# Adding expert outputs of batches 0 to 5 by accumulating transfers from GpSimd's queue

## The diff under test

For batches 0 to 5 GpSimd issues transfers that add `expert_out` straight onto `x_all` (`accum_op=ALU.add`): first the six of the first half, once all scatters have landed and the feed-forward sums of these batches are done, and then the six of the second half, each behind the first half of its batch. GpSimd's pair additions and VectorE's additions for these batches are gone. SyncE loads only the halves of batches 6 and 7, and stores batches 0 to 5 each when its second accumulating transfer has landed, after it has issued the loads of batch 7. Batches 6 and 7 are still added on VectorE.

```diff
--- before.py
+++ after.py
@@ -198,7 +198,6 @@
         yc = [t_.rearrange("p (c d) -> p c d", d=D)
               for t_ in (aT_all[:, :], xn_rows[:, :, :].rearrange("p c w -> p (c w)")[:, 0:NT * D])]
 
-        PAIRS = range(2, 6)
         UP_BANKS = ((5, 7, 6, 7), (6, 7, 6, 7))
         LISTS = 2 * NT + 2 * NE
 
@@ -296,20 +295,18 @@
             for q in range(4):
                 sp.wait_ge(back_dma[q], 16 * ((NM - q // 2 + 1) // 2))
             sp.wait_ge(s("x1_ready"), 2 * MID + 2)
-            for b in range(NBATCH - 1):
-                for k in range(2):
-                    load_y(k, b)
-
-            def store(b):
-                sp.wait_ge(s("sum_done"), b + 1)
-                sp.dma_start(out_v[:, b], x_all[:, b * TPB:(b + 1) * TPB, :]).then_inc(s("out_dma"), 16)
-            for b in range(2):
-                store(b)
+            for k in range(2):
+                load_y(k, MID)
+
             sp.wait_ge(s("x1_ready"), NG)
             for k in range(2):
                 load_y(k, NBATCH - 1)
-            for b in range(2, NBATCH - 1):
-                store(b)
+            for b in range(NBATCH - 1):
+                if b < MID:
+                    sp.wait_ge(y_in[1][b], 16)
+                else:
+                    sp.wait_ge(s("sum_done"), 1)
+                sp.dma_start(out_v[:, b], x_all[:, b * TPB:(b + 1) * TPB, :]).then_inc(s("out_dma"), 16)
             for h in range(2):
                 sp.wait_ge(s("res_done"), NG - 1 + h)
                 c = (NG - 2 + h) * GT
@@ -408,13 +405,16 @@
                         yo[:, n % RY, t, :], None, bounds_check=2 * TOKENS - 1, oob_is_err=False)\
                         .then_inc(back_dma[q], 16)
 
-            def sum_y(b):
-                for k in range(2):
-                    pool.wait_ge(y_in[k][b], 16)
-                y0 = yc[0][:, b * TPB:(b + 1) * TPB, :]
-                g.tensor_tensor(y0, y0, yc[1][:, b * TPB:(b + 1) * TPB, :], ALU.add).then_inc(s("pair_done"), 1)
-            for b in PAIRS:
-                sum_y(b)
+
+            for q in range(4):
+                pool.wait_ge(back_dma[q], 16 * ((NM - q // 2 + 1) // 2))
+            pool.wait_ge(s("res_done"), 2 * MID)
+            for k in range(2):
+                for b in range(MID):
+                    if k == 1:
+                        pool.wait_ge(y_in[0][b], 16)
+                    g.dma_start(x_all[:, b * TPB:(b + 1) * TPB, :], ye_v[k, :, b], accum_op=ALU.add)\
+                        .then_inc(y_in[k][b], 16)
 
         @block.scalar
         def _(act):
@@ -926,10 +926,6 @@
             def add_y(b, after):
                 dve.wait_ge(*after)
                 xb = x_all[:, b * TPB:(b + 1) * TPB, :]
-                if b in PAIRS:
-                    dve.wait_ge(s("pair_done"), b - PAIRS[0] + 1)
-                    v.tensor_tensor(xb, xb, yc[0][:, b * TPB:(b + 1) * TPB, :], ALU.add).then_inc(s("sum_done"), 1)
-                    return
                 halves[0] += 1
                 dve.wait_ge(y_in[0][b], 16)
                 v.tensor_tensor(xb, xb, yc[0][:, b * TPB:(b + 1) * TPB, :], ALU.add).then_inc(s("half_sum"), 1)
@@ -944,15 +940,12 @@
                     for h in range(2):
                         divide(b + 1, h)
                 if b == NBATCH - 1:
-                    for y in range(2, b):
-                        add_y(y, (s("res_done"), 2 * y + 2))
+                    add_y(MID, (s("res_done"), 2 * MID + 2))
                     add_y(b, (s("x1_added"), b + 1))
-                    dve.wait_ge(s("sum_done"), NBATCH)
+                    dve.wait_ge(s("sum_done"), 2)
                 if ff:
                     add_ff(b, 0)
                 if b == MID:
-                    for y in range(2):
-                        add_y(y, (s("res_done"), 2 * y + 2))
                     for q in range(4):
                         dve.wait_ge(back_dma[q], 16 * ((NM - q // 2 + 1) // 2))
                 if proj:
```

## What the kernel has to compute

```python
def _L0_attn_ref(src, ...):
    attn_out = _linear_attention(_layer_norm(src, g1, be1), qkv_w, qkv_b, out_w, out_b)
    x = src + attn_out
    h = gelu(_layer_norm(x, g2, be2) @ w1 + b1)
    return x + h @ w2 + b2

def _L0_ffn_ref(x, gate_w, dense_1_w, dense_1_b, dense_2_w, dense_2_b):
    weights, sel = top_k(xf @ gate_w, k=2)
    weights = softmax(weights)
    h = swiglu(einsum('ecd,td->tec', dense_1_w, xf) + dense_1_b)
    y = einsum('edf,tef->ted', dense_2_w, h) + dense_2_b
    return einsum('tkd,tk->td', take_along_axis(y, sel), weights)

xn = _layernorm(x)
x = x + _L0_attn_ref(xn, ...) + _L0_ffn_ref(xn, ...)
```

## Where the time went without the edit

| what | value |
|---|---|
| time, median of 3 runs | 545.25 us (545.17 to 545.71) |
| time of the profiled execution | 544.08 us |
| span of the profiled execution | 542.0 us |
| busy: PE, DVE, ACT, POOL | 470.5, 409.0, 327.3, 346.7 us |
| mean ns of one `x_all` addition of 128x1024 on DVE (lines 931, 935) | 1218 |
| last DVE addition of the feed-forward, line 874 | begins at 538.89 us, takes 0.69 us |

### One profiled run, no edit

The page is one execution under the profiler, slowest core; times in us unless marked ns, Lnnn a source line. Parts: engine busy times, 40 slices in busy tenths (PEclk is TensorE's granted clock), DMA queues, the critical chain, the costliest instruction groups (busy, mean ns, idle before and its releaser), DMA issues. The chain is left out here.

```text
span 542.0 us, 11727 instructions
## 1 busy us (share of the span) xinstructions
PE 470.5 (87%) x3581; PEld 428.8 (79%) x3581; DVE 409.0 (75%) x1040; ACT 327.3 (60%) x734; POOL 346.7 (64%) x334
## 2 busy tenths in 40 slices
PE   2766656899999999999579999999999999999666
PEld 2566445788888888888479998999999999998545
DVE  6996899778585858575757777787877877773985
ACT  1888433638383838384557776777777777764221
POOL 8453047777767777777417676778777776773510
PEclk9989878899999999999879999999999999999969
DMA  7300001111111111111167877777687777743954
GB/s 267 115 2 0 1 21 57 50 57 53 56 45 51 52 56 50 57 52 56 58 208 190 244 200 211 222 224 223 191 258 200 239 219 230 226 118 139 390 223 181
DMA packets 46695, 74.42 MB, mean 137 GB/s; under 512 B 9341, under 2 KB 28809, under 8 KB 46634
## 3 DMA queue, kind: packets, MB, share of 16 engines
q1 hardware_dynamic: 37482, 55.53, 34.1%
q0 software_dynamic: 9152, 18.15, 9.7%
HBM read 51.17 MB, written 23.39 MB: 138 GB/s over the span
## 5 line engine op out<-in xcount | busy, mean ns | idle before, releaser
L378 POOL DMA_INDIRECT expert_rows<-xn_rows,slot_u x128 | 127.7, 997 | 65.4 <-issue 37.8
L993 DVE TENSOR_TENSOR w_split<-ew_ring,w_split 128x512 fp32r<-128x512 f32 x71 | 49.3, 694 | 46.6 <-ACT w_split L563 46.5
L1277 PE MATMUL banks<-w_ring,hs 128*128 128x128 f32 x568 | 82.9, 282 | 0.5 <-DVE hs L1006 0.5
L406 POOL DMA_INDIRECT expert_out<-bb,eq x48 | 55.6, 1159 | 33.8 <-ACT bb L580 17.7
L1277 PEld LDWEIGHTS banks<-w_ring,hs 128*128 128x128 f32 x568 | 75.3, 193 | 1.6 <-DVE hs L1006 0.7
L1253 PE MATMUL banks<-xT_p,w_split 128*128 128x256 f32 x426 | 69.0, 298 | 6.4 <-DVE xT_p L987 6.4
L1263 PE MATMUL banks<-xT_p,w_split 128*128 128x256 f32 x426 | 71.5, 296 | 0.0
L406 POOL DMA_INDIRECT expert_out<-bb,ek x48 | 55.6, 1159 | 15.2 <-issue 12.8
L406 POOL DMA_INDIRECT expert_out<-bb,x x46 | 52.0, 1130 | 17.3 <-issue 12.0
L1253 PEld LDWEIGHTS banks<-xT_p,w_split 128*128 128x128 f32 x426 | 56.1, 193 | 8.0 <-DVE w_split L993 6.7
L1263 PEld LDWEIGHTS banks<-xT_p,w_split 128*128 128x128 f32 x426 | 61.6, 194 | 0.0
(11 more groups left out here) (214 smaller groups left out, 955.6 us busy)
## 6 DMA issues: line engine op xcount, KB each, us to landing
ew_ring<-in_ew SPq DMA_DIRECT2D x71, 256.0 KB
w_ring<-in_ew2g SPq DMA_DIRECT2D x71, 129.0 KB
x_all<-in_src SPq DMA_DIRECT2D x8, 512.0 KB, 4.4
aT_all<-expert_out SPq DMA_DIRECT2D x8, 512.0 KB, 10.0
xn_rows<-expert_out SPq DMA_DIRECT2D x8, 512.0 KB, 10.6
out<-x_all SPq DMA_DIRECT2D x7, 512.0 KB, 2.9
eq<-expert_rows SPq DMA_DIRECT2D x24, 132.0 KB
ek<-expert_rows SPq DMA_DIRECT2D x24, 132.0 KB
```

Of the source, the lines that this page charges most:

```text
L378: g.indirect_dma_start(xs, bass.IndirectOffsetOnAxis(ap=index, axis=0), src, None)\
L406: g.indirect_dma_start(ye, bass.IndirectOffsetOnAxis(ap=xg[n % RX][:, t, D:D + 1].bitcast(U32), axis=0), yo[:, n % RY, t, :], None, bounds ...
L993: v.tensor_tensor(w1_split[:, n % RS, 1, :], ew_ring[:, n % RW, :], w1_split[:, n % RS, 0, :], ALU.subtract).then_inc(s("w1_low"), 1)
L1277: mm(banks[:, 6 + n % 2, t * D:(t + 1) * D], hs[:, n % 2, c * MT + t * P:c * MT + (t + 1) * P], w2_ring[:, u, c * D:(c + 1) * D], start=(c ...
```

## On the chip

Change in run time: +0.56%.

| | before | after |
|---|---|---|
| time, median | 545.25 us (544.09 to 545.81) | 548.41 us (547.48 to 548.96) |
| ratio, 95% interval | | 1.0056 [1.0039, 1.0073] |
| time of the profiled execution | 544.08 us | 548.58 us |
| span of the profiled execution | 542.0 us | 546.6 us |
| last VectorE instruction ends | 539.58 us | 531.39 us |

The account below looks back on a forecast made before the run. The transfers, not TensorE, were to set the end: 495.2 + 31 + 14 gives 540 us, about 3 for gaps and last store, 3.25 from span to time: near 546.5 us, range 536.5 to 560; computation alone near 537.4.

Parts of the forecast that it names:

- The three slow VectorE instructions lose 6.4 us: In batch 7's second normalization, three tiny VectorE instructions of 2.3 us, held up by GpSimd's pair additions, lose 6.4 us.
- VectorE's additions give 1.44 us more: Four VectorE additions for batches 2 to 5 ahead of batch 7's: only TensorE's 1.44 us wait goes.
- An accumulating transfer costs twice a copy, about 31 us: Twelve 512 KB transfers behind the scatters: reading the destination doubles plain copies' 15 us to about 31 us.
- The transfers start at 495.2 us; loads and stores need 14 us, gaps and the last store 3 us: Behind the scatters, landed 495.2 us: batch 6 and 7 loads plus stores 14 us, dependent-transfer gaps and last store 3 us.
- The time stands 3.25 us above the span: At the kernel's end: the kernel time is 3.25 us longer than the span, giving near 546.5 us.
- the prediction's sum: End of the span: 495.2 + 31 + 14 gives 540 us, plus about 3 for gaps and the last store.
- The other side: Accumulating costs at most one and a half copies, transfers end by 534 us, hidden; kernel about 537.5 us (faster: 0.41).

## Review

### Why the prediction was right

The main cause of the slowdown: adding 6.29 MB onto the sums took the transfer engines 31.6 us, where loading the same bytes had taken 14.8 us. With the adding turned into plain copies on the same queue (which leaves sums out), and nothing else changed, the kernel took 537.3 us instead of 548.4. The computation did end 8.2 us sooner, but the span now ends 15.2 us behind it, with the last store (546.6 against 531.4 us). The mechanism was forecast; that the time rose at all rested on a price that was a guess, the chances stood near even (0.50 for slower, 0.41 for faster), and the stated range, 536.5 to 560 us, held the time of plain copies too. So the direction was in part luck.

- *The three slow VectorE instructions lose 6.4 us.* Right. They take 0.17 us each after the change. With GpSimd's pair additions alone cut to 8 columns, the path from batch 7's attention to the last sum became 6.36 us shorter, although the transfer engines were as full as before. The Trainium skill, SBUF — State Buffer, section "Who interferes with whom", says that a VectorE instruction with two SBUF inputs contends with a GpSimd instruction that reads SBUF, that the port pair they share is an exclusive lock, and that the order of issue decides which of the two is blocked. The trace agrees for the first of the three, an addition of two SBUF operands: it began at 508.77 us, 0.09 us behind the pair addition, and ended at 511.06, when that one (to 511.03) was over. The other two, which read one tile each, were held in the same way: they began 0.07 and 0.09 us behind a pair addition and took 2.3 us each, to its end.
- *VectorE's additions give 1.44 us more.* Right by the traces: TensorE's wait of 1.44 us for VectorE is gone, and the path lost 7.93 us in all, 1.57 more than by the pair additions. Four additions of 1.2 us vanished from VectorE's queue just ahead of the last batch, and most of their time had been hidden behind TensorE's work. No run took these additions away by themselves.
- *An accumulating transfer costs twice a copy, about 31 us.* Right, though a guess: 31.6 us, 2.0 times the copies of the same sizes on the same queue (15.6 us). That the destination's read is what doubles it was argued, not shown; the runs show the price alone. The Trainium skill, Collectives: The Full Stack, section "The bandwidth ceiling: the fold count and why AG ≠ RS ≠ AR", puts the halved rate of a reducing transfer between cores down to its two source reads, at a measured ratio of 1.93. The 2.0 here is near that ratio, but no run here separates the reads.
- *The transfers start at 495.2 us; loads and stores need 14 us, gaps and the last store 3 us.* Too early and too small; these are the terms that were mis-sized. The first accumulating transfer was issued at 496.94 us, 1.7 us later. From there to the end of the span, 546.6 us, passed 49.7 us; less the 31.6 us of adding, 18.1 us are left for loads, stores and gaps, where the prediction had 17. The loads and stores alone held the engines for 17.1 us (27.2% of 63 us), as they are 6.29 MB and not 5.8, and each MB took 2.7 us instead of 2.4. With 0.6 us more for the adding itself these two make the 3.4 us by which the span ended later than the 543.2 us of the prediction's sum.
- *The time stands 3.25 us above the span.* Too large: in the profiled execution it is 2.0 us. The prediction had set a median against the span of another execution; in that execution alone the distance had been 2.1 us. This gave back part of the miss, so that 546.5 us stood against 548.41 measured.

The other side, accumulating at one and a half times a copy's price or less with the transfers hidden behind the computation, did not come about. The run with plain copies shows what a copy's price would have brought, 537.3 us. At one and a half times (an estimate from the measured terms: 496.94 + 23.4 + 18.1) the span would have ended near 538.4 us, behind the computation's 531.4; so the time forecast for that side, 537.5 us, was too short for its upper bound.

### What to carry to other kernels

Before work is handed from an engine to accumulating transfers, add up the transfer engines' time in that stretch at twice the price of a copy, and compare it with where the computation ends: full engines at half the rate can cost more than the freed instructions give. Look at which tiny instructions of the critical path last as long as a neighbour on GpSimd; taking away that neighbour made the path to the last sum 6.4 us shorter here, and it doesn't need the accumulating transfers. (The run that showed it left the sums out; a kernel that does them elsewhere has to pay for them there.) Once the transfer engines are full, letting stores start sooner helps little: with the accumulating transfers in an order that let the first store start 8.4 us sooner, the end came no sooner.

### What the runs showed of the hardware

The transfer rate of the profile counts an added byte once: with adding and with copying alike, GpSimd's queue shows 10,880 packets and 24.44 MB. The engines are full at 211 and 212 GB/s in stretches of adding (507 to 513 us, with nine accumulating transfers and with twelve in the other order), and at 408 to 418 where they copy. An accumulating transfer took longer to issue on GpSimd as well; its line 416 in the tile view of the change, and in that of the run with copies (min/median/max ns):

```profile
L416 POOL DMA_DIRECT2D x_all<-expert_out x12: 866/925/2587, 496.9 to 521.2; - x12
```

```profile
L416 POOL DMA_DIRECT2D x_all<-expert_out x12: 537/537/602, 499.1 to 511.6; - x12
```

That is 0.93 us against 0.54 us in the median for one transfer of 512 KB. It did not set the end, since the engines stayed full.
